# Loads of an attention kernel issued in order of first use, and a weight product moved to a later round

**Trace summary.** The page is one execution under the profiler, slowest core; times in us unless marked ns, Lnnn a source line. Parts: engine busy times, 40 slices in busy tenths (PEclk is TensorE's granted clock), DMA queues, the critical chain, the costliest instruction groups (busy, mean ns, idle before and its releaser), DMA issues.

```text
span 760.7 us, 15297 instructions
## 1 busy us (share of the span) xinstructions
PE 646.1 (85%) x5200; PEld 478.6 (63%) x5200; DVE 483.0 (63%) x2185; ACT 401.9 (53%) x965; POOL 155.2 (20%) x213
## 2 busy tenths in 40 slices
PE   2577887989999998989899898999898988988686
PEld 2355565757676767767676767677676766666444
DVE  4312647676766657676767767586767677674653
ACT  2034372747466483757465664837474655647142
POOL 4103030313112130313122121303131221301100
PEclk9569799999999899999999999999999999999767
DMA  8514243341515143342505151433315061510200
GB/s 289 134 30 110 68 100 92 89 104 47 125 31 149 50 106 93 90 109 58 134 21 145 45 146 53 106 93 95 105 55 142 7 154 46 130 48 12 65 19 19
DMA packets 74076, 66.84 MB, mean 88 GB/s; under 512 B 38912, under 2 KB 65040, under 8 KB 71056
## 3 DMA queue, kind: packets, MB, share of 16 engines
q1 hardware_dynamic: 74000, 65.88, 33.2%
HBM read 49.14 MB, written 15.99 MB: 86 GB/s over the span
## 4 chain that ended last, share of the span: by engine, by line
PE 34%; DVE 30%; issue 19%; ACT 10%; DMA 3%; POOL 2%; SPq 1%; DVEq 0%; ACTq 0%; POOLq 0%
DVE masked L932 10%; PE bank_a L383 7%; DVE m L868 7%; PE bank_b L503 4%; PE bank_c L561 3%; PE bank_d L383 3%; ACT L739 3%; PE bank_b L383 2%; ACT up L739 2%; DVE p L951 2%; PE bank_a L431 2%; ACT p L790 2%; ACT p L758 2%; DVE m L932 2%; PE bank_c L383 2%
## 5 line engine op out<-in xcount | busy, mean ns | idle before, releaser
L932 DVE CUSTOM_DVE_ANT_0 masked<-bank_c,m_l 128x128 f32<-128x128 f32 x512 | 113.3, 287 | 35.0 <-issue 33.4
L951 DVE TENSOR_TENSOR p<-bank_c,m_s 128x512 f32<-128x512 f32 x128 | 82.3, 684 | 27.5 <-PE bank_c L551 27.4
L711 ACT ACTIVATE p<-bank_a 128x512 f32<-128x512 f32 x128 | 71.0, 596 | 49.2 <-PE bank_a L449 49.1
L868 DVE TENSOR_REDUCE m<-bank_a 128x2 f32<-128x512 f32 x128 | 81.3, 683 | 19.4 <-PE bank_a L431 18.8
L758 ACT ACTIVATE p<-p 128x512 f32<-128x512 f32 x128 | 74.0, 624 | 10.8 <-DVE p L951 10.6
L503 PE MATMUL bank_b<-w_down,up 128*128 128x256 f32 x256 | 61.5, 383 | 6.4 <-ACT up L739 6.4
L431 PE MATMUL bank_a<-k0s,q0s 97*128 97x256 bf16 x256 | 50.1, 290 | 16.6 <-DVE m L868 8.9
L383 PEld LDWEIGHTS bank_b<-n_t,w_up 128*128 128x128 f32 x512 | 60.2, 196 | 5.4 <-ACT n_t L732 5.1
L383 PE MATMUL bank_b<-n_t,w_up 128*128 128x128 f32 x512 | 61.6, 280 | 1.7 <-ACT n_t L732 1.7
L449 PE MATMUL bank_a<-q0s,k0s 100*128 100x128 bf16 x512 | 49.2, 225 | 16.4 <-ACT p L711 10.1
L503 PEld LDWEIGHTS bank_b<-w_down,up 128*128 128x128 f32 x256 | 47.3, 190 | 20.7 <-ACT up L739 13.4
(11 more groups left out here) (164 smaller groups left out, 1297.9 us busy)
## 6 DMA issues: line engine op xcount, KB each, us to landing
q1s<-q1d SPq DMA_DIRECT2D x48, 192.0 KB
k0d<-k0p SPq DMA_DIRECT2D x16, 384.0 KB, 2.8
k0s<-k0d SPq DMA_DIRECT2D x16, 384.0 KB, 4.5
h_t<-in_both_t SPq DMA_DIRECT2D x16, 256.0 KB, 2.9
k0s<-k0d SPq DMA_DIRECT2D x16, 256.0 KB, 5.0
q0d<-q0p SPq DMA_DIRECT2D x16, 192.0 KB, 2.3
q0s<-q0d SPq DMA_DIRECT2D x16, 192.0 KB, 2.7
q1d<-q1p SPq DMA_DIRECT2D x16, 192.0 KB, 2.3
```

Source lines behind the costliest of these rows:

```text
L711: act.activation(p0[:, s, 4 * g:4 * g + 4, :].rearrange("p h q -> p (h q)"), tile("a", u, k)[:, :], ACT.Exp, scale=1.0 / D0).then_inc(read ...
L868: dve.tensor_reduce(m0[:, 2 * n:2 * n + 2], tile("a", u, A_S + n)[:, :].rearrange("p (h n) -> p h n", h=2), AX_X, ALU.max, negate=True).th ...
L932: ins = dve.tensor_tensor_reduce(masked[:, n % 2, g, :], tile("c", u, C_S + n)[:, g * P:(g + 1) * P], m_l[:, slot, :], 1.0, LOWEST, ALU.ad ...
L951: dve.tensor_tensor(p1[:, kv * G1:(kv + 1) * G1, :], tile("c", u, C_ST + kv)[:, :].rearrange("p (g s) -> p g s", g=G1), m_s[:, u % SLOTS, ...
```

**Starting point.**

| | us |
|---|---|
| time, median of three (lowest, highest) | 757.52 (756.16, 760.62) |
| profiled execution, its own time | 762.54 |
| profiled execution, its span | 760.7 |
| TensorE busy | 646.1 (85%) |
| VectorE busy | 483.0 (63%) |
| ScalarE busy | 401.9 (53%) |
| GpSimd busy | 155.2 (20%) |
| issue of the first load (`wq0`), the second (`cols`), the third (`wk0`) | 0.72, 1.18, 1.64 |
| issue of the fourth load (`h_t`), the fifth (`x_a`) | 2.11, 2.59 |
| first store of the queries `q0d` issued, landed | 19.72, 23.71 |

**Computes.**

```python
# L0: x are 128 latents, ctx 128 context rows; 16 heads of 16
h  = concat([ctx, x]);  q = x @ q_w + q_b;  k, v = split(h @ kv_w + kv_b)
a  = softmax(where(mask, q @ k.T / 16, -inf)) @ v
y  = rmsnorm(a @ out_w + out_b + x) * postnorm_w
x  = gelu(y @ mlp_w1 + mlp_b1) @ mlp_w2 + mlp_b2 + x
# L1: 32 query heads, 8 key heads of 8, then a layernorm
x  = layernorm(gqa(x @ Wq + bq, ctx @ Wk + bk, ctx @ Wv + bv, mask) @ Wo + bo + x) * gamma + beta
# L2: attention over 256 channels;  L3: attention over 128 context rows
x  = l2_attention(x, ctx) + x
x  = x + alpha * (softmax(x @ w_q.T @ (ctx_ @ w_k.T).T / 16) @ (ctx_ @ w_v.T)) @ w_o.T
```

**Patch.** Seven loads on one semaphore and eighteen on another become three (`wq0`, `cols`, `wk0`), six and sixteen. The features of unit 0 are issued ahead of `wk0`, its rows behind it. The second set, on `s_weights1`, has what the rest of the first round needs; the step `start` waits for it. The third set is issued inside the first `a_gather`, behind the loads of the stacks, and the engines wait for it where they first use it. The L3 weight products move from `start` into a step `fuse`, which stands behind `b_project` of unit 0, in the third round; the copies of the products on ScalarE move with them. The copy of the identity to bfloat16 on ScalarE moves into `start`.

```diff
@@ -30,7 +30,7 @@
 LOWEST = -3.4028234e38
 M0_COLS = 3
 EPS = 1.0e-6
-WEIGHTS0, WEIGHTS, CONSTANTS = 7, 18, 10
+WEIGHTS0, WEIGHTS1, WEIGHTS, CONSTANTS = 3, 6, 16, 10
 SLOTS, X_SLOTS, V_SLOTS, R_SLOTS = 2, 3, 3, 3
 HEAD1 = OUT_W // 2
 BANKS = {"a": 2, "b": 2, "c": 2, "d": 2}
@@ -46,7 +46,7 @@
 LOAD, FIRST, SECOND, THIRD, FOURTH, FIFTH = 0, 1, 2, 3, 4, 5
 ROUND = [
     (FOURTH, "d_scale"), (SECOND, "b_down", 1), (SECOND, "b_add"), (SECOND, "b_turn"), (THIRD, "c_weights", 3),
-    (FIRST, "a_residual"), (FIRST, "b_residual"), (FIFTH, "d_output"), (SECOND, "b_project"), (FOURTH, "d_turn"),
+    (FIRST, "a_residual"), (FIRST, "b_residual"), (FIFTH, "d_output"), (SECOND, "b_project"), (SECOND, "fuse"), (FOURTH, "d_turn"),
     (SECOND, "b_stack"), (THIRD, "c_attend"), (FIRST, "a_scores", 0), (FOURTH, "d_context_values"),
     (FIRST, "a_scores", 1), (THIRD, "c_turn"), (FIRST, "a_scores", 2), (FOURTH, "d_attend"), (FIRST, "a_scores", 3),
     (FIRST, "a_split"), (THIRD, "c_join"), (FOURTH, "d_context_keys"), (THIRD, "c_out"), (FOURTH, "d_x"),
@@ -203,7 +203,7 @@
         read = {s: signals(f"{s}_read", BANKS[s]) for s in BANKS}
 
 
-        s_weights0, s_weights = signal("s_weights0"), signal("s_weights")
+        s_weights0, s_weights1, s_weights = signal("s_weights0"), signal("s_weights1"), signal("s_weights")
         s_ha, s_xa, s_mask_i, s_mask_row = signals("s_ha", SLOTS), signals("s_xa", X_SLOTS), signal("s_mask_i"), signal("s_mask_row")
         s_q0_store, s_k0_store, s_q1_store, s_k1_store = (signal(n) for n in ("s_q0_store", "s_k0_store", "s_q1_store", "s_k1_store"))
         s_q0_stack, s_k0_stack, s_q1_stack, s_k1_stack = (signals(n, SLOTS) for n in ("s_q0_stack", "s_k0_stack", "s_q1_stack", "s_k1_stack"))
@@ -281,26 +281,28 @@
                         src = src.rearrange("(o f) -> o f", o=1).broadcast_to([P, src.shape[0]])
                     sp.dma_start(dst if name in ("wq3", "wk3", "wv3", "wo3") else dst[:], src).then_inc(sem, 16)
 
-            def load(u):
+            def load_features(u):
                 before_made(sp, "b", u, B_KV, back=SLOTS)
                 before_made(sp, "a", u, A_Q, A_K, A_V, back=SLOTS)
                 sp.dma_start(h_t[:, u % SLOTS], both_t[u]).then_inc(s_ha[u % SLOTS], 16)
+
+            def load_rows(u):
                 before(sp, s_res0, u - X_SLOTS + 1)
                 before(sp, s_resb, u - X_SLOTS + 1)
                 sp.dma_start(x_a[:, u % X_SLOTS], x[u]).then_inc(s_xa[u % X_SLOTS], 16)
                 before(sp, s_mask_b, u)
                 sp.dma_start(mask_i[:], mask0[u]).then_inc(s_mask_i, 16)
 
-            load_weights(((wq0, "wq0"), (cols, "cols"), (wk0, "wk0")), s_weights0)
-            load(0)
-            load_weights(((wv0, "wv0"), (bv0, "bv0"), (bo0, "bo0"), (ident, "ident")), s_weights0)
-            load_weights(((wv3, "wv3"), (wo3, "wo3"), (wq3, "wq3"), (wk3, "wk3"), (wkv1, "wkv1"), (wo0, "wo0"), (w_up, "w_up"),
-                          (w_down, "w_down"), (b_down, "b_down"), (wq1, "wq1"), (wo1, "wo1"), (bo1, "bo1"), (gamma, "gamma"),
-                          (beta, "beta"), (wq2, "wq2"), (wk2, "wk2"), (wv2, "wv2"), (bv2, "bv2")), s_weights)
+            load_weights(((wq0, "wq0"), (cols, "cols")), s_weights0)
+            load_features(0)
+            load_weights(((wk0, "wk0"),), s_weights0)
+            load_rows(0)
+            load_weights(((ident, "ident"), (wv0, "wv0"), (bv0, "bv0"), (bo0, "bo0"), (wkv1, "wkv1"), (b_down, "b_down")), s_weights1)
 
             def a_load(u):
                 if u > 0:
-                    load(u)
+                    load_features(u)
+                    load_rows(u)
 
             def start(u):
                 if u == 0:
@@ -329,6 +331,10 @@
                 sp.wait_ge(s_k0_store, 16 * (u + 1))
                 for of, to, n in ((0, 3, 3), (1, 1, 2), (2, 0, 1)):
                     sp.dma_start(k0s[D0 * to:D0 * (to + n), slot].rearrange("r h q -> r (h q)"), rows(k0d[slot], of, n)).then_inc(s_k0_stack[slot], 16)
+                if u == 0:
+                    load_weights(((wo0, "wo0"), (w_up, "w_up"), (w_down, "w_down"), (wq1, "wq1"), (wv3, "wv3"), (wo3, "wo3"), (wq3, "wq3"),
+                                  (wk3, "wk3"), (wo1, "wo1"), (bo1, "bo1"), (gamma, "gamma"), (beta, "beta"), (wq2, "wq2"), (wk2, "wk2"),
+                                  (wv2, "wv2"), (bv2, "bv2")), s_weights)
 
             def a_maxima(u):
                 wait_read(sp, "a", u, A_M)
@@ -388,9 +394,12 @@
             def start(u):
 
                 if u == 0:
-                    pe.wait_ge(s_weights, 16 * WEIGHTS)
+                    pe.wait_ge(s_weights1, 16 * WEIGHTS1)
                     pe.wait_ge(s_const, CONSTANTS)
                     pe.wait_ge(s_ones, 1)
+
+            def fuse(u):
+                if u == 0:
                     for n, (left, right) in enumerate(((wk3, wq3), (wv3, wo3))):
                         for m in range(KT):
                             mm = dense(bank["c"][n][:, m * H:(m + 1) * H], lambda t: left[:, t, m * P:(m + 1) * P], lambda t: right[:, t, :])
@@ -476,6 +485,8 @@
                 mm.then_inc(made["a"], 1)
 
             def a_out(u):
+                if u == 0:
+                    pe.wait_ge(s_weights, 16 * WEIGHTS)
                 wait_read(pe, "a", u, A_FT)
                 wait_bank(pe, "a", u, A_OUT)
                 dense(tile("a", u, A_OUT)[:, 0:H], lambda t: f0t[:, t, :], lambda t: wo0[:, t, :]).then_inc(made["a"], 1)
@@ -661,7 +672,7 @@
                 wait_bank(pe, "d", u, D_OUT)
                 pe.matmul(tile("d", u, D_OUT)[:, 0:H], p3t[:], vv3[:], start=True, stop=True).then_inc(made["d"], 1)
 
-            each_round(pe, dict(start=start, a_project=a_project, a_values=a_values, a_scores=a_scores, a_maxima=a_maxima, a_weights=a_weights,
+            each_round(pe, dict(start=start, fuse=fuse, a_project=a_project, a_values=a_values, a_scores=a_scores, a_maxima=a_maxima, a_weights=a_weights,
                                 a_attend=a_attend, a_turn=a_turn, a_join=a_join, a_out=a_out, b_keys=b_keys, b_norm=b_norm, b_up=b_up,
                                 b_down=b_down_, b_turn=b_turn, b_project=b_project, b_keep=b_keep, c_scores=c_scores, c_maxima=c_maxima,
                                 c_weights=c_weights, c_attend=c_attend, c_turn=c_turn, c_join=c_join, c_out=c_out,
@@ -673,12 +684,15 @@
         def _(act):
             act.wait_ge(s_weights0, 16 * WEIGHTS0)
             act.activation(bq1[:], bq1_raw, ACT.Copy, scale=float(D1) ** -0.5).then_inc(s_const, 1)
-            act.activation(ident_bf[:], ident[:], ACT.Copy).then_inc(s_const, 1)
 
             def start(u):
                 if u == 0:
-                    act.wait_ge(s_weights, 16 * WEIGHTS)
+                    act.wait_ge(s_weights1, 16 * WEIGHTS1)
+                    act.activation(ident_bf[:], ident[:], ACT.Copy).then_inc(s_const, 1)
                     act.wait_ge(s_const, CONSTANTS)
+
+            def fuse(u):
+                if u == 0:
                     for n, dst in enumerate((key3, val3)):
                         act.wait_ge(s_fused, n + 1)
                         act.activation(dst[:].rearrange("p t h -> p (t h)"), bank["c"][n][:, :], ACT.Copy).then_inc(s_fused_read, 1)
@@ -802,7 +816,7 @@
                 act.wait_ge(s_m3, 2 * u + 2)
                 act.activation(p3[:], tile("d", u, D_S3)[:, 0:P], ACT.Exp, bias=m3s[:], scale=1.0 / 16, accum_out=sum3[:]).then_inc(read_of("d", u, D_S3), 1)
 
-            each_round(act, dict(start=start, a_project=a_project, a_weights=a_weights, a_attend=a_attend, a_join=a_join, a_out=a_out, b_keys=b_keys,
+            each_round(act, dict(start=start, fuse=fuse, a_project=a_project, a_weights=a_weights, a_attend=a_attend, a_join=a_join, a_out=a_out, b_keys=b_keys,
                                  b_norm=b_norm, b_up=b_up_, b_turn=b_turn, b_project=b_project, c_weights=c_weights,
                                  c_attend=c_attend, c_join=c_join, d_context=d_context, d_context_keys=d_context_keys,
                                  d_context_values=d_context_values, d_query=d_query, d_scores=d_scores, d_turn=d_turn, d_x=d_x,
@@ -825,7 +839,7 @@
 
             def start(u):
                 if u == 0:
-                    dve.wait_ge(s_weights, 16 * WEIGHTS)
+                    dve.wait_ge(s_weights1, 16 * WEIGHTS1)
                     dve.wait_ge(s_const, CONSTANTS)
 
             def middle(rest, pieces, sem, rested):
@@ -970,6 +984,8 @@
                     wait_read(dve, "c", u, C_OUT)
                     dve.bn_stats(st1[:], y1[:]).then_inc(s_ln, 1)
                 elif part == 1:
+                    if u == 0:
+                        dve.wait_ge(s_weights, 16 * WEIGHTS)
                     dve.wait_ge(s_ln, 5 * u + 1)
                     dve.memset(spare[:, 0:1], 0.0)
                     dve.bn_aggr(mv1[:], st1[:]).then_inc(s_ln, 1)
@@ -1041,7 +1059,7 @@
 
             def start(u):
                 if u == 0:
```

(4 more changed lines are left out.)

**Predicted.** Until the first scores the kernel was taken as one chain without overlap, from loads to scores. The terms -5.3 - 1.3 + 1.1 + 0.8 = -4.7 us gave about 752.8 us, 8 times in 10 between 749.0 and 757.0.

**After the run.** Faster: a run takes 0.74% less time than it did.

The changed kernel took 753.58 us and the kernel before 759.89 us, medians of 20 runs each; the ratio is 0.9926, with a 95% interval of 0.9898 to 0.9953, so the change is worth 0.5 to 1.0%, 3.6 to 7.8 us. The profiled execution took 752.12 us (span 750.3 us).

What follows compares the result with a forecast made beforehand.

Steps and rivals of the forecast that it cites:

- The earlier start: Start of unit 0: TensorE, needing only the first four loads, starts near 5.8 us, about 5.3 us earlier.
- The start was taken as a term by itself: Chain up to the first scores: what shortens it moves everything behind it, so the start's 5.3 us counts in full.
- Less time from the store of the keys' pieces to the scores: Unit 0, key store's issue to first scores: 10.95 us becomes unit 1's 9.67 us without large weights, 1.3 us gained.
- The store of the row maxima of unit 0's scores, behind the weights: Unit 0's 12 KB maxima store comes some 6 us earlier, while 4.3 MB of weights still drain: 0.8 us lost.
- The L3 weight products in the later round: Ahead of unit 1's scores: sixteen matmuls take 3.62 us against 2.55 us idle, about 1.1 us onto the chain.
- The rival by which the products would put 4.1 us on the chain at the low clock: Before unit 1's scores: products take 6.69 us, adding 4.1 us; with stacks some 6 us later, about 761 us; slower 0.05.

**Why the prediction was nearly right in its sum and wrong in two of its terms.**

The main cause of the gain is that the chain of unit 0, the first of the 16, from its loads to its first scores is shorter, and only the two parts of the new load order together make it so. The projections start behind three loads and the features instead of behind seven loads (6.56 us instead of 11.15), and SyncE and the queues are free when the first stores come. With both, unit 0's reciprocal is 3.8 us earlier (49.96 for 53.79 us) and unit 1's as well (90.07 for 93.86 us). (The reciprocal of its softmax sums marks the end of a unit's scores.) With the three-load wait alone, the large weights issued straight behind, unit 0's reciprocal was 2.5 us later than before; with the large weights moved alone, the wait still for seven loads, it was 0.8 us later. These two come from one profile each; three profiles of the kernel before have the reciprocal at 53.6 to 54.2 us, two of the changed kernel at 49.5 and 50.0 us.

Point by point:

- **The earlier start, given as 5.3 us: the mechanism was right, the size 0.7 us too large.** The key weights took 4.40 us to land where they now stand in fourth place, and 3.7 us was the time of the third place. Part of the 0.7 us is scatter: in a second profile of the changed kernel TensorE started at 6.20 us, and at 5.95 to 6.39 us in three more kernels with the same first loads. Another 0.4 us of the lead went to the keys' projection, 3.62 us for 3.22, which is no effect of the change, as it took 3.22 to 3.62 us in three profiles of the kernel before.
- **The start was taken as a term by itself, as if an earlier start moved everything behind it; this step failed.** The term held only because the change has both parts. SyncE issues in program order: with the three-load wait and the large weights straight behind, TensorE started at 5.95 us, but SyncE issued loads until 19.2 us, the first store of the queries was issued at 20.01 us (15.54 in the changed kernel), and it took 5.87 us instead of 2.3.
- **Less time from the store of the keys' pieces to the scores, given as 1.3 us: right.** From that store's issue to the first scores it is 9.72 us, for 10.95 before, a gain of 1.2 us, and 9.72 us again with the large weights moved alone.
- **The store of the row maxima of unit 0's scores, behind the weights, allowed 0.8 us: right mechanism, too small.** The 12 KB store took 4.22 us on the chain, and unit 0's lead shrank by 1.4 us between its first reduction (-5.2 us) and its reciprocal (-3.8 us). With thirteen of the sixteen loads issued behind that store, its reader no longer waited for it and 1.0 us came back. The Trainium skill, in "DMA: Bandwidth & Descriptors", section "Two DMAs through the same engine are not ordered", says that within one queue of one DMA engine descriptors start in order; the trace agrees, as the 12 KB store, issued behind 4.3 MB of loads on the same queue, took 4.22 us.
- **The L3 weight products in the later round, given as 1.1 us lost: this term was wrong, no loss shows.** They do delay unit 1's scores, whose lead falls to 3.3 us. But TensorE works up to the scores instead of idling 2.55 us ahead of them, and in the first profiles of the two kernels the scores ran at a granted clock of 1.00 instead of 0.50, that is 2.4 instead of 1.2 GHz: their matmuls took 276 ns in the mean, for 407. The other profiles bear this out: 276 to 341 ns in all six with the products in the later round (clock 0.67 to 0.98 over the scores), 362 to 407 ns in all four with the products in their old place (0.50 to 0.65). By unit 1's reciprocal the lead was 3.8 us again, and with the products moved alone nothing was added between the two units' reciprocals (40.08 us, 40.07 before). That distance scatters in either place: 40.1 to 42.0 us in the six, 40.1 to 42.2 us in the four. The rival by which the products would put 4.1 us on the chain at the low clock did not come about: they took 3.62 us.
- **The total.** The terms as measured, the key store's issue 4.2 us earlier, 1.2 us less from there to the scores and 1.6 us lost behind them, give -4.2 - 1.2 + 1.6 = -3.8 us, where the prediction had -4.7 and the medians have -6.3 us, with an interval of 3.6 to 7.8 us. (The 1.6 us lie between the start of unit 0's scores, 5.4 us early, and its reciprocal, 3.8 us early.) That the forecast of 752.8 us came so near the measured 753.58 us is in part luck: it was counted from a median of 757.52 us in three runs, and the kernel before took 759.89 us in the twenty runs beside the changed kernel.

What lies between 3.8 and 6.3 us is not shown to be an effect of the change. The stretch behind unit 1 differs by as much between two executions of one program: from unit 1's reciprocal to unit 15's the kernel before took 586.95 us in one profile and 580.51 us in another, with a granted clock of 0.94 and 0.99 from 195 to 310 us. The work behind unit 1 is not changed: in six profiles in which the granted clock from unit 1's reciprocal to the end was 0.97, this stretch took 660.1 to 660.5 us, whether in the kernel before (660.39), the changed kernel (660.23), with the products moved alone (660.50 and 660.14), with the three-load wait alone (660.46) or with the large weights moved alone (660.07). In the four other profiles with all the work, two of the kernel before, one of the changed kernel and one of it with thirteen loads later still, the clock was 0.95 or 0.96 and the stretch took 663.7 to 667.7 us. So only more or fewer falls of the clock could make a difference there. One candidate, that the products' place keeps the clock up more often, got no clear answer. The kernel before with the products moved alone gave ratios of 0.9947 (0.9916 to 0.9977) and 0.9975 (0.9938 to 1.0012), and with the large weights moved as well 0.9965 (0.9930 to 0.9999), though unit 0's reciprocal came no earlier in any of the three; that would fit some 2 to 4 us through the clock. Against it, the changed kernel without any products was as fast as with them (0.9915 and 0.9921 of the kernel before). That the products help by having left the start, and not by standing in the later round, would fit both and was not tried. The 3.8 us are inside the interval of the measured ratio, near its lower end, so the measured time does not require anything more, nor does it rule it out.

**What to carry to other kernels.**

Loads sorted by first use pay only if the engine that issues them, and the queues, are also free when the first stores of the chain come: sort the whole program of that engine, the stores included, not only the loads among themselves. What is pushed back must not land in front of the next small transfer of the chain; here one 12 KB store behind the weights took back some 1.0 to 1.4 of 5.2 us. Compare two single profiles only over the stretch in which the work differs, and take a second profile of one and the same kernel before anything in the later rounds is explained.

**What the runs showed of the hardware that was not expected.**

- The 64 KB identity matrix took 6.33 us to land before, and 6.17 us with no large weight behind it in the queues, but 3.1 us in the changed kernel, where it is issued ahead of a 256 KB weight and of two bias rows that are spread over 128 partitions instead of behind them, and 3.0 us in that same order with all the large weights straight behind. Here what was issued behind this load did not hold it up, and what was issued ahead of it did. The bias loads may be the cause; they were not tried by themselves.
- Executions of one program differ by far more than single steps of this change: 756.56 and 764.26 us for two profiled executions of the kernel before. Between them the granted clock falls to half for short stretches in other rounds (0.50 from 255 to 261 us in the first profile of the kernel before); a round without a fall takes 41.2 us, and rounds with one 42.2 to 43.4 us, in the kernel before as in the changed one.
